# Cross attention, feed-forward and a second attention on one core: the first feed-forward product as seven block products

## The chip, the cores and the metric

The kernel runs on one core of a Trainium2 chip. The metric is the device time in microseconds (us). TensorE multiplies matrices, VectorE (DVE in the profile), ScalarE (ACT) and GpSimd (POOL) work on what lies in the on-chip memory (SBUF), and the first two of them also on TensorE's result banks (PSUM); SyncE (SP) issues most transfers.

## The reference

For each of 16 batches: x of 512 queries by 512 features, ctx of 120 keys by 512 features, eight heads of 16.

```python
Qh, Kh, Vh = heads(x @ W_q), heads(ctx @ W_k), heads(ctx @ W_v)
attn = softmax(Qh Kh^T / 4)
X = x + concat(attn Vh) @ W_o                # x1 in the kernel
h = relu(X @ w1.T + b1)                      # "up"
x2 = h @ w2.T + b2 + X                       # "down"
out = x2 + softmax(x2 ctx^T) ctx             # "late" attention
```

All is in float32. The kernel gets that precision from three matmuls on a rounded part (hi) and a rest (lo): hi hi, hi lo, lo hi.

## The kernel before

Features lie on partitions, so an activation is four chunks of 128 partitions by 512 queries. The work is a pipeline of two halves: in `step(pair, p)` batch b is in its late half (up, down, late attention) and batch a = b + 1 in its early half (ranks, scores, values, heads' merge, output projection, x1). A first step has no late half, step 0 (`first`) has its own order, a loop takes the middle ones, and the last steps have no next or no early half. There are 16 late halves in all.

Nothing is scheduled by a planner: each engine has its own order written out by hand, and semaphores join them, so an instruction that waits holds back all that stands behind it on its engine.

TensorE's order in a middle step: `rank(0..3)`, `up(0)`, `rank(4..7)`, `up(1)`, `late_transpose` of the previous batch, `transpose_maxima`, `up(2)`, `up(3)`, `score(0..5)`, output 0 of the previous batch, `score(6)`, `score(7)`, outputs 1 to 3, `weigh_values(0)` and `(1)`, `project_q` for the batch after, seven `down(n)`, four `project_out(c)`, `late_scores`. `up(f)` makes one chunk of 128 hidden features from four chunks of x1: 12 matmuls of 512 columns. `down` already is seven products of blocks of 256 by 256 (the scheme of Strassen and Winograd): factors of w2 (W11, S1, ...), sums of h's blocks, partial results u1 and u2 copied between banks by ScalarE (L686, L695), and each product 12 matmuls of 256 columns (L1332).

What the other engines do around it: ScalarE rounds x1 (L757), takes the late exponentials (L731), relu (L667), rounds the next x (L700), copies the maxima (L716), adds b2 to x1 (`bias_x1`, L705), eight exponentials (L724), `part_evens` (L743, L744: the even heads' sums and numerators into two buffers), rounds h (L681) and the keys (L749), rounds q, copies u1 and u2, and rounds attnT (L753). VectorE takes maxima (L910), normalises late probabilities (L970), forms and splits sums of h (L916, L919, L922, L928), adds outputs (L1016), merges the heads (L983, L988), inverts the sums (L996) and divides, splits attnT (L1011), and forms x2 and x1. `h_first` lies in attnT. GpSimd forms lo parts: of x1 (L581), of the next x (L525), of the later h sums (L536) and of the keys (L574). SP loads and stores.

At the start GpSimd also splits w1 (L547), sets memory for the values of groups 1 and 2 (L551), splits x (L525), clears k_stack (L563), which SP's `load_k(1, first_rows=True)` waits for, sums w2's blocks (L507 and on) and splits w2 (L519). In step 0 the exponentials wait for w2's last split.

## Time and profile before

| | us |
|---|---|
| median of three runs | 692.37 (689.18 to 693.05) |
| profiled execution | 692.49 |
| its span, first to last instruction | 690.7 |
| TensorE busy | 667.3 (97%) |
| VectorE, ScalarE, GpSimd busy | 484.9, 405.6, 320.5 |

The span is what the trace shows; the execution's own time has 1.8 us around it. A busy TensorE is not TensorE at its peak, since matmuls overlap and their ends are modelled: what one costs is read from start to start. The granted clock is full speed over nearly all of the span.

### The profile page before, as it was taken

How to read it: one execution, taken by the hardware profiler on the slowest of the kernel's cores; microseconds unless marked ns; L12 is line 12 of the kernel's file. 1: busy time of each engine (PE TensorE's matmuls, PEld its weight loads, DVE VectorE, ACT ScalarE, POOL GpSimd, SP SyncE). 2: the span in 40 equal slices, each digit the busy share in tenths (PEclk: the TensorE clock that was granted, in tenths of full speed). 3: DMA queues.
4: the chain of work that ended last, by engine and by line, in shares of the span. 5: the costliest groups of instructions: out<-in, count | busy, mean ns of one | idle time of the engine just before them, and what ended most of it. 6: DMA issues, size and time to landing. Idle time of an engine off the chain costs nothing.

```text
span 690.7 us, 12602 instructions
## 1 busy us (share of the span) xinstructions
PE 667.3 (97%) x4236; PEld 558.9 (81%) x4236; DVE 484.9 (70%) x745; ACT 405.6 (59%) x827; POOL 320.5 (46%) x254
## 2 busy tenths in 40 slices
PE   5999899999999999999999999999999999999996
PEld 4887687969888696988879697887969788797886
DVE  5584767758595775859587675958767696866754
ACT  5647648384664838465573837557383746628361
POOL 3839634435444443644543463444346345422530
PEclk9999999999999999999999999999999999999999
DMA  9886433526263352526245242724524262521011
GB/s 313 272 247 199 118 94 115 125 79 151 76 182 88 120 114 88 144 76 186 84 136 135 81 114 76 194 75 136 133 79 118 87 183 77 162 50 63 15 61 62
DMA packets 43216, 84.71 MB, mean 123 GB/s; under 512 B 11345, under 2 KB 23073, under 8 KB 39577
## 3 DMA queue, kind: packets, MB, share of 16 engines
q1 hardware_dynamic: 42761, 83.64, 41.7%
q10 hardware_dynamic: 432, 0.77, 0.3%
q8 instruction: 14, 0.23, 0.1%
q14 instruction: 9, 0.07, 0.0%
HBM read 50.96 MB, written 33.18 MB: 122 GB/s over the span
## 4 chain that ended last, share of the span: by engine, by line
PE 79%; ACT 7%; DMA 6%; DVE 2%; issue 2%; POOL 2%; SPq 1%; POOLq 0%; ACTq 0%; DVEq 0%
PE early L1332 12%; PE late L1132 10%; PE late L1332 9%; PE late L1134 9%; PE late L1133 9%; PE evens L1346 8%; DMA xT<-xT_dram 5%; PE early L1132 3%; PE early L1225 2%; PE evens L1275 2%; ACT x1T L705 2%; PE early L1133 2%; PE early L1134 2%; PE odds L1275 2%; PE early L1253 2%
## 5 line engine op out<-in xcount | busy, mean ns | idle before, releaser
L581 POOL TENSOR_TENSOR x1T_lo<-x1T,x1T_hi 128x512 fp32r<-128x512 f32 x64 | 79.6, 1271 | 86.7 <-ACT x1T_hi L757 86.7
L525 POOL TENSOR_TENSOR xT_lo<-xT,xT_hi 128x512 fp32r<-128x512 f32 x60 | 81.1, 1384 | 82.0 <-ACT xT_hi L700 82.0
L1132 PE MATMUL late<-x1T_hi,w1T_hi 128*128 128x512 f32 x256 | 102.0, 398 | 1.2 <-ACT hT L667 1.2
L1133 PE MATMUL late<-x1T_lo,w1T_hi 128*128 128x512 f32 x256 | 100.2, 392 | 0.0
L1134 PE MATMUL late<-x1T_hi,w1T_lo 128*128 128x512 f32 x256 | 100.0, 391 | 0.0
L536 POOL TENSOR_TENSOR hT_lo<-inv_sum,hT_hi 128x512 fp32r<-128x512 f32 x16 | 20.8, 1297 | 152.4 <-ACT hT_hi L681 152.4
L910 DVE TENSOR_REDUCE neg_max<-early 128x4 f32<-128x480 f32 x128 | 75.2, 651 | 7.9 <-PE early L1225 7.0
L757 ACT CAST x1T_hi<-x1T 128x512 fp32r<-128x512 f32 x64 | 39.3, 620 | 65.5 <-DVE x1T L1030 63.7
L1332 PE MATMUL early<-hT_hi,w_hi 128*128 128x256 f32 x256 | 72.8, 284 | 2.3 <-POOL hT_lo L536 2.3
L1332 PE MATMUL early<-hT_lo,w_hi 128*128 128x256 f32 x256 | 72.4, 283 | 0.0
L1332 PE MATMUL early<-hT_hi,w_lo 128*128 128x256 f32 x256 | 72.4, 283 | 0.0
L536 POOL TENSOR_TENSOR hT_lo<-hT,hT_hi 128x512 fp32r<-128x512 f32 x48 | 62.0, 1305 | 9.6 <-ACT hT_hi L681 9.4
L1346 PEld LDWEIGHTS evens<-late_keysT,x2T 128*128 128x128 f32 x496 | 57.8, 192 | 1.2
L667 ACT ACTIVATE hT<-late,b 128x512 f32<-128x512 f32 x64 | 44.2, 691 | 24.3 <-PE late L1134 24.2
L1346 PE MATMUL evens<-late_keysT,x2T 128*128 128x120 f32 x496 | 57.8, 275 | 0.0
L1132 PEld LDWEIGHTS late<-x1T_hi,w1T_hi 128*128 128x128 f32 x256 | 48.1, 188 | 11.6 <-ACT hT L667 2.4
L1332 PE MATMUL late<-hT_hi,w_hi 128*128 128x256 f32 x192 | 55.5, 289 | 2.0 <-DVE x2T L956 1.3
L1134 PEld LDWEIGHTS late<-x1T_hi,w1T_lo 128*128 128x128 f32 x256 | 48.1, 188 | 10.6
L996 DVE RECIPROCAL swapped_sum<-swapped_sum 128x256 f32<-128x256 f32 x32 | 55.7, 1741 | 0.1
L1133 PEld LDWEIGHTS late<-x1T_lo,w1T_hi 128*128 128x128 f32 x256 | 48.2, 188 | 8.3
L1332 PE MATMUL late<-hT_lo,w_hi 128*128 128x256 f32 x192 | 54.3, 283 | 0.0
L1332 PE MATMUL late<-hT_hi,w_lo 128*128 128x256 f32 x192 | 54.3, 283 | 0.0
(219 smaller groups left out, 1681.9 us busy)
## 6 DMA issues: line engine op xcount, KB each, us to landing
outT_dram<-x2T SPq DMA_DIRECT2D x64, 256.0 KB, 2.0
xT<-xT_dram SPq DMA_DIRECT2D x15, 1024.0 KB, 5.7
q_stack<-q_kept SPq DMA_DIRECT2D x30, 384.0 KB, 5.7
q_kept<-wo SPq DMA_DIRECT2D x30, 256.0 KB, 2.3
late_keysT<-ctxT_dram SPq DMA_DIRECT2D x17, 240.0 KB, 2.6
q_kept<-wq SPq DMA_DIRECT2D x15, 256.0 KB, 2.4
keys<-ctx_dram SPq DMA_DIRECT2D x16, 240.0 KB, 6.7
k_stack<-k_kept SPq DMA_DIRECT2D x30, 90.0 KB, 2.6
```

Of the source, the lines that this page charges most:

```text
L525: nc.gpsimd.tensor_tensor(xT_lo[:, c, :], xT[p][:, c, :], xT_hi[:, c, :].bitcast(fp32), SUB).then_inc(x_split, 1)
L536: nc.gpsimd.tensor_tensor(as_block(hT_lo[:, place, :]), h_whole[n], as_block(hT_hi[:, place, :]).bitcast(fp32), SUB).then_inc(h_late_split, 1)
L581: nc.gpsimd.tensor_tensor(x1T_lo[:, c, :], x1T[:, c, :], x1T_hi[:, c, :].bitcast(fp32), SUB).then_inc(x1_split, 1)
L667: nc.scalar.activation(hT[:, c, :], late[c % 2][:, :], ACT.Relu, bias=b1[:, c:c + 1]).then_inc(h_done, 1)
L757: nc.scalar.copy(x1T_hi[:, c, :], x1T[:, c, :]).then_inc(x1_rounded, 1)
L910: nc.vector.reduce_max(by_slot, scores, AX.X, negate=True).then_inc(max_done, 1)
L996: nc.vector.reciprocal(swapped_sum[:, HALVES[half]], swapped_sum[:, HALVES[half]]).then_inc(inv_swapped, 1)
L1132: nc.tensor.matmul(out, w_hi, m_hi, start=first and n == 0, stop=False)
L1133: nc.tensor.matmul(out, w_hi, m_lo, start=False, stop=False)
L1134: result = nc.tensor.matmul(out, w_lo, m_hi, start=False, stop=last and n == len(pairs) - 1)
L1332: result = nc.tensor.matmul(out, w[:, factor, cols], h[:, place, rows], start=not adds and m == 0 and c == 0 and k == 0, stop=c == 1 and k ...
L1346: last = nc.tensor.matmul(bank[:, n * KEYS:(n + 1) * KEYS], x2T[:, c, t * PART:(t + 1) * PART], late_keysT[:, c, :], start=c == 0 and n == ...
```

## The change

The up product becomes seven block products as down is: w1 gets four sums (formed by GpSimd, as w2's) and is split as seven factors; x1's blocks get their sums: x1_first by VectorE, third (T3), second (T2) and the last by GpSimd. `up(n)` for n from 0 to 6 takes the place of `up(f)`; partial results are copied by ScalarE between banks (`copy_up_u1`, `copy_up_u2`) and into `up_side` in SBUF; VectorE takes relu of block h11 and adds `up_side` to two blocks, and ScalarE takes relu of three blocks, each as two halves. `part_evens` writes straight into head_sum and attnT, and the merge adds in place; as attnT is also h_first, `part_evens` now waits for h_first's split. `bias_x1` moves behind the rounds of the keys. The late transposes move to another bank and the maxima's to early[1]. x is loaded as two halves. Group 3 of the keys is loaded later, behind `load_k` and w1's last split; three splits of w2's sums go from GpSimd to VectorE, the sum and one split of w2 move ahead.

```diff
+UP_PRODUCTS = [(W11, 0, 0, False), (S1, 1, 1, False), (S2, 2, 2, True), (W12, 0, 0, True),
+               (S3, 3, 3, True), (S4, 1, 2, True), (W22, 2, 3, True)]
...
+        x1_whole = [queries_of(x1T, 0, 0), x1_first, x1_third, x1_second, queries_of(x1T, 1, 0), queries_of(x1T, 1, 1), x1_second]
+        up_banks = [late[0], late[1], odds, late[1]]
...
@@ SP @@
             load_k(1, first_rows=True)
+            sp.wait_ge(w1_split, 7)
+            load_group(3, range(3))
             keep_v(1)
             sp.wait_ge(pv_mm, 2)
             sp.dma_start(w2T, w2T_d).then_inc(w2_loaded, 16)
...
@@ GpSimd @@
+                def sum_x1(n):
+                    if n == 1:
+                        pool.wait_ge(x1_done, CHUNKS * a + 4)
+                        pool.wait_ge(x1_summed, 3 * a + 1)
+                        nc.gpsimd.tensor_tensor(x1_third, queries_of(x1T, 1, 1), queries_of(x1T, 0, 1), SUB).then_inc(x1_summed, 1)
+                    else:
+                        pool.wait_ge(x1_summed, 3 * a + 2)
+                        nc.gpsimd.tensor_tensor(x1_second, x1_third, queries_of(x1T, 0, 0), ADD).then_inc(x1_summed, 1)
                 if not has_late:
-                    for c in range(CHUNKS):
-                        pool.wait_ge(w1_rounded, c + 1)
-                        nc.gpsimd.tensor_tensor(w1T_lo[:, c, :], w1T[:, c, :], w1T_hi[:, c, :].bitcast(fp32), SUB).then_inc(w1_split, 1)
+                    sum_w1()
+                    for n in range(3):
+                        split_w1(n)
+                    sum_last_w1()
+                    for n in range(3, 7):
+                        split_w1(n)
...
+                if has_late:
+                    split_x1(3, b)
+                    split_x1(4, b)
+                    sum_last_x1()
+                    split_x1(2, b)
+                    split_x1(5, b)
+                    split_x1(6, b)
                 if first:
...
+                    for n in (0, 2, 6):
                         split_w2(n)
                 if has_early and has_next:
                     split_x(a + 1, p)
                 if not has_late:
                     pool.wait_ge(score_mm, HEADS)
                     nc.gpsimd.memset(k_rank.bitcast(fp32), 0.0).then_inc(rows_set, 1)
                     sum_w2()
-                    pool.wait_ge(pv_mm, 2)
-                    for j in range(2):
-                        nc.gpsimd.memset(v_home[3][j], 1.0).then_inc(group_ones_set, 1)
+                    split_w2(1)
+                    sum_last_w2()
...
                 if has_early:
-                    for c in range(CHUNKS):
...
+                    split_x1(0, a)
+                    sum_x1(1)
+                    sum_x1(2)
+                    split_x1(1, a)
...
@@ ScalarE @@
                 def part_evens():
                     act.wait_ge(pv_mm, 2 * a + 1)
+                    if has_late:
+                        act.wait_ge(h_split, 3 * b + 2)
+                    nc.scalar.activation(head_sum[:, :], evens[:, :], ACT.Identity, scale=pair_rows[:, 1:2]).then_inc(even_sum_done, 1)
+                    nc.scalar.activation(attnT[:, :], evens[:, :], ACT.Identity, scale=pair_rows[:, 0:1]).then_inc(even_numer_done, 1)
...
@@ ScalarE, the step without a late half @@
                     round_group_k(1)
+                    for n in range(3, 6):
+                        round_w1(n)
                     for i in range(4, HEADS):
                         exp(i)
                     part_evens()
+                    round_w1(6)
...
@@ ScalarE, the other steps @@
+                copy_up_u1()
+                round_x1(4, b)
                 if not first:
                     late_exps(b - 1)
-                relu(0)
...
+                copy_up_side()
+                round_x1(5, b)
+                if has_next and not first:
+                    round_x(0)
+                copy_up_u2()
+                round_x1(6, b)
+                if has_early:
                     copy_maxima()
                 if not first:
                     round_late_probsT(b - 1)
...
+                    round_x(1)
+                relu(0)
                 round_h(0)
+                relu(1)
+                if has_early:
+                    for i in range(4):
                         exp(i)
+                relu(2)
+                if has_early:
+                    for i in range(4, HEADS):
+                        exp(i)
+                round_h(1)
+                if has_early:
+                    part_evens()
                 round_h(2)
                 round_h(3)
...
                 round_keys()
+                bias_x1()
                 if has_next:
                     round_q(a + 1, late[0])
                 copy_u1()
...
@@ VectorE, behind the eight maxima @@
+                relu_h11()
+                sum_up(0)
                 if not first:
                     split_late_probsT(b - 1)
+                sum_up(1)
                 split_h(0)
...
+                for n in range(3):
+                    sum_h(n)
+                if has_early:
+                    if not first:
+                        out(b - 1, 0)
+                    split_h(1)
+                    if not first:
+                        for c in range(1, CHUNKS):
+                            out(b - 1, c)
...
                 merge_heads()
...
@@ VectorE, behind x2 @@
+                for c in range(3):
                     x1(c)
+                sum_x1(0)
+                x1(3)
...
@@ TensorE @@
+            def block_product(bank, w_hi, w_lo, factor, m_hi, m_lo, place, adds):
+                for m in range(2):
+                    out = as_block(bank[:, :])[:, m, :]
+                    for c in range(2):
+                        cols = slice(c * 256 + m * PART, c * 256 + (m + 1) * PART)
+                        rows = slice(c * 256, (c + 1) * 256)
+                        for k, (w, x) in enumerate([(w_hi, m_hi), (w_hi, m_lo), (w_lo, m_hi)]):
+                            result = nc.tensor.matmul(out, w[:, factor, cols], x[:, place, rows], start=not adds and m == 0 and c == 0 and k == 0,
+                                                      stop=c == 1 and k == 2, skip_group_check=True)
+                return result
...
+                def up(n):
+                    factor, place, bank, adds = UP_PRODUCTS[n]
...
+                    pe.wait_ge(x1_split, 7 * b + n + 1)
+                    if n == 2:
+                        pe.wait_ge(up_u1_copied, b + 1)
+                    if n == 4:
+                        pe.wait_ge(up_u2_copied, b + 1)
+                    if n == 6:
+                        pe.wait_ge(up_summed, 2 * b + 1)
+                    block_product(up_banks[bank], w1_hi, w1_lo, factor, x1T_hi, x1T_lo, place, adds).then_inc(up_mm, 1)
...
                 up(0)
+                up(1)
                 if has_early:
                     for i in range(4, HEADS):
                         rank(i)
-                up(1)
+                up(2)
+                up(3)
                 if not first:
                     late_transpose(b - 1)
                 if has_early:
                     transpose_maxima()
-                up(2)
-                up(3)
+                for n in range(4, 7):
+                    up(n)
```

## Rows read from the trace of the kernel before

**Rows 1.** Timeline, TensorE, one step (start us, us, engine, line, operation, count).

```profile
328.07 0.40 PE L1132 MATMUL early<-attnT_hi,wo_hi 128*128 128x512 f32 x1
...
335.29 0.40 PE L1132 MATMUL late<-x1T_hi,w1T_hi 128*128 128x512 f32 x1
...
338.09 1.06 PE L1225 MATMUL early<-k_stack,q_stack 112*128 112x240 f32 x8
...
338.99 0.40 PE L1132 MATMUL late<-x1T_hi,w1T_hi 128*128 128x512 f32 x1
...
341.72 0.60 PE L1356 MATMUL odds<-ident,late_norm 128*120 128x128 f32 x4
...
348.15 0.73 PE L1253 MATMUL early<-q_stack,k_score 49*120 49x512 f32 x4
...
357.51 0.28 PE L1332 MATMUL early<-hT_hi,w_hi 128*128 128x256 f32 x1
...
358.94 0.28 PE L1332 MATMUL early<-hT_hi,w_hi 128*128 128x256 f32 x1
...
367.63 0.40 PE L1132 MATMUL early<-attnT_hi,wo_hi 128*128 128x512 f32 x1
```

**Rows 2.** Timeline, ScalarE, the same step (in brackets: idle before, ended by).

```profile
335.27 0.36 ACT L731 ACTIVATE late_probs<-evens,late_neg_max 128x120 f32<-128x120 f32 x1 [2.91 <-DVE late_neg_max L963]
...
345.20 2.56 ACT L705 ACTIVATE x1T<-x1T,b 128x512 f32<-128x512 f32 x4
...
352.30 1.14 ACT L724 ACTIVATE probs<-early 120x512 f32<-120x512 f32 x2
...
353.91 0.69 ACT L743 ACTIVATE even_sum<-evens,pair_rows 128x512 f32<-128x512 f32 x1 [0.47 <-PE evens L1275]
...
356.10 0.62 ACT L749 CAST keys_hi<-keys 120x512 fp32r<-120x512 f32 x1
...
359.14 0.57 ACT L686 COPY late<-early 128x512 f32<-128x512 f32 x1 [0.85 <-PE early L1332]
```

**Rows 3.** Timeline, VectorE, the same step.

```profile
338.51 2.35 DVE L910 TENSOR_REDUCE neg_max<-early 128x4 f32<-128x480 f32 x4 [0.24 <-PE early L1225]
...
345.94 1.79 DVE L916 TENSOR_TENSOR attnT<-hT 128x512 f32<-128x512 f32 x1
...
352.10 0.68 DVE L919 TENSOR_TENSOR inv_sum<-hT 128x512 f32<-128x512 f32 x1
...
354.86 0.75 DVE L983 SCALAR_TENSOR_TENSOR swapped_sum<-odds,pair_rows,even_sum 128x512 f32<-128x512 f32 x1 [0.28 <-PE odds L1275]
...
365.90 0.75 DVE L1011 TENSOR_TENSOR attnT_lo<-attnT,attnT_hi 128x256 fp32r<-128x256 f32 x2
```

**Rows 4.** Timeline, GpSimd, the same step.

```profile
330.49 4.97 POOL L581 TENSOR_TENSOR x1T_lo<-x1T,x1T_hi 128x512 fp32r<-128x512 f32 x4 [5.55 <-ACT x1T_hi L757]
...
345.37 1.82 POOL L525 TENSOR_TENSOR xT_lo<-xT,xT_hi 128x512 fp32r<-128x512 f32 x1
```

**Rows 5.** Timeline, GpSimd, the start.

```profile
19.34 4.99 POOL L547 TENSOR_TENSOR w1T_lo<-x2T,w1T_hi 128x512 fp32r<-128x512 f32 x4 [2.14 <-ACT w1T_hi L653]
...
24.39 3.00 POOL L551 MEMSET x2T<- 120x512 f32 x4
...
32.41 0.90 POOL L563 MEMSET k_stack<- 112x960 f32 x1
...
43.90 1.28 POOL L507 TENSOR_TENSOR probs<-probs 128x512 f32<-128x512 f32 x1 [10.59 <-DMA probs<-w2T_dram]
```

**Rows 6.** Timeline, SyncE's queue, the start.

```profile
33.39 0.82 SPq L363 DMA_DIRECT2D k_stack<-k_kept  x2
...
37.55 0.44 SPq L424 DMA_DIRECT2D probs<-w2T_dram  x1
```

**Rows 7.** Timeline, ScalarE, the start.

```profile
34.24 0.69 ACT L743 ACTIVATE even_sum<-evens,pair_rows 128x512 f32<-128x512 f32 x1 [1.41 <-PE evens L1275]
...
67.80 2.06 ACT L724 ACTIVATE probs<-early 120x512 f32<-120x512 f32 x4 [1.48 <-PE early L1253]
```

More of the change, by code:

```diff
@@ L650, in _ @@
             round_group_k(0)
-            act.wait_ge(w1_loaded, 16)
-            for c in range(CHUNKS):
-                nc.scalar.copy(w1T_hi[:, c, :], w1T[:, c, :]).then_inc(w1_rounded, 1)
+            for n in range(3):
+                round_w1(n)
             copy_group_v(0)
@@ L683, in copy_u1 @@
                 def copy_u1():
+                    if has_early and not first:
+                        act.wait_ge(out_done, CHUNKS * b)
+                    act.wait_ge(h_done, 3 * b + 3)
                     act.wait_ge(down_mm, 7 * b + 1)
@@ L734, in round_late_probsT @@
                 def round_late_probsT(n_late, half=None):
-                    bank = odds if half is None else half_banks[half][1]
+                    bank = evens if half is None else half_banks[half][1]
                     width = len(TILES_OF[half]) * PART
@@ L775, in step @@
                     round_group_k(3)
[L776 to L777 removed]
+                    for n in range(4):
+                        round_x1(n, a)
                     copy_group_v(3)
@@ L833, in step @@
                     round_attn(1)
-                    for c in range(CHUNKS):
-                        round_x1(c)
+                    for n in range(4):
+                        round_x1(n, a)
                 else:
@@ L973, in split_late_probsT @@
                 def split_late_probsT(n_late, half=None):
-                    bank = odds if half is None else half_banks[half][1]
+                    bank = evens if half is None else half_banks[half][1]
                     queries, width = QUERIES_OF[half], len(TILES_OF[half]) * PART
@@ L1120, in step @@
                 x2(3)
-                for c in range(CHUNKS):
+                for c in range(3):
                     x1(c)
+                sum_x1(0)
+                x1(3)
                 late_maxima()
@@ L1233, in transpose_maxima @@
                     pe.wait_ge(max_done, HEADS * (a + 1))
+                    bank = early[1] if has_late else evens
                     for t in range(TILES):
-                        last = nc.tensor.transpose(evens[0:HEADS, t * PART:(t + 1) * PART], neg_max[:, t, :], ident[:, :])
+                        last = nc.tensor.transpose(bank[0:HEADS, t * PART:(t + 1) * PART], neg_max[:, t, :], ident[:, :])
                     last.then_inc(maxT_mm, 1)
@@ L1324, in down @@
                         pe.wait_ge(x2_done, CHUNKS * b + 2)
-                    for m in range(2):
-                        out = as_block(down_banks[bank][:, :])[:, m, :]
-                        for c in range(2):
-                            cols = slice(c * 256 + m * PART, c * 256 + (m + 1) * PART)
-                            rows = slice(c * 256, (c + 1) * 256)
-                            passes = [(w2_hi, hT_hi), (w2_hi, hT_lo), (w2_lo, hT_hi)]
-                            for k, (w, h) in enumerate(passes):
-                                result = nc.tensor.matmul(out, w[:, factor, cols], h[:, place, rows], start=not adds and m == 0 and c == 0 and k == 0,
-                                                          stop=c == 1 and k == 2, skip_group_check=True)
-                    result.then_inc(down_mm, 1)
+                    block_product(down_banks[bank], w2_hi, w2_lo, factor, hT_hi, hT_lo, place, adds).then_inc(down_mm, 1)
                 def late_scores(chunks, half=None):
@@ L1352, in late_transpose @@
                 def late_transpose(n_late, half=None):
-                    bank = odds if half is None else half_banks[half][1]
+                    bank = evens if half is None else half_banks[half][1]
                     pe.wait_ge(late_norm_done, n_late + 1 + (half or 0))
@@ L1454, in step @@
                 if has_next:
-                    if first:
-                        pe.wait_ge(h_done, CHUNKS * b + 3)
-                    else:
-                        pe.wait_ge(out_done, CHUNKS * b)
+                    if not first:
+                        pe.wait_ge(out_done, CHUNKS * (b - 1) + 1)
                     project_q(a + 1, late[0])
```

288 lines of the change are left out of this document (168 added, 120 removed).

## The prediction

> **What bounds it now.** I read the page's busy shares and slices first: TensorE is far the busiest engine, evenly over the span. Then the timeline of each engine over one step from the middle (batch of the stage called late), and last the start, up to the first exponentials of step 0. On TensorE [rows 1] the step runs from one first output projection (328.07) to the next (367.63): 39.56 us. Three stretches make it up: 7.22 us from there to the first matmul of the up product (335.29), 12.86 us to the first score (348.15), 19.48 us to the next output projection. No row of them has an idle mark, so TensorE's own time sets the step. The reader should also see who is only just in time. ScalarE ends its exponentials at 352.30 + 1.14 = 353.44 (I call this E) and copies u1 until 359.71 [rows 2], while the third down product starts at 357.51 + 2 x 1.43 = 360.37 [rows 1]: 0.66 us to spare. VectorE merges the heads from 354.86 without a break to the split of attnT, done at 366.65 [rows 3]: 0.98 us ahead of the projection that needs it. So two other chains stand within 1 us of setting the step.
>
> **TensorE's part.** Twelve 512-column matmuls take 2.80 us (335.29 to 338.09) and 2.73 us (338.99 to 341.72); twelve of 256 columns, one block product, take 358.94 - 357.51 = 1.43 us [rows 1]. Up goes from 48 wide ones to seven block products: about 11.05 to 10.0 us. That saves 1.0 us a step, 16 us in sixteen, if nothing else moves. By the Trainium skill's "TensorE: Matmul & The Clock Gate", section "Wait — 56ns, not 53.3ns?", matmuls follow each other by columns at 2.4 GHz plus about 2.5 ns; by that 48 wide ones would take 10.4 us, the 84 narrow ones 9.2 us, and the sum would be 19 us saved. The rows show slower starts, so the 16 stands.
>
> **Up to the scores.** GpSimd takes 4.97 us for four operations of this size, so 1.25 each [rows 4]. It now does seven x1 splits where four stood, and three sums, 1.3 each: 7.6 us more a step, in one queue. Its first split waits for ScalarE's round of chunks 0 and 1, so it starts at about -4.2 (times from here are from the first up matmul); third, second and the split of x1_first follow, and the last is done at 1.4 to 2.1 (VectorE's new x1_first, 0.7, falls beside GpSimd's split; the upper end is one of them waiting for the other). The second product, ready at 1.43, stands 0 to 0.7. Later splits come every 1.25 us and the products every 1.43, so they keep up. The weak place is the maxima's transpose after the fourth product. ScalarE now copies u1 of up (0.57 [rows 2], after the first product, so 1.65 to 2.2), rounds a block (0.6) and only then does the late exponentials, which began at 335.27, at 0, before [rows 2]: four of 0.36, so until 4.15. VectorE's late normalisation follows, then the second four maxima, 2.35 us [rows 3]. GpSimd works without a break there; a VectorE operation with both inputs in SBUF took 1.79 us where GpSimd was at work (345.94, beside the GpSimd row of 345.37 to 347.19) against 0.68 at 352.10 where it was not [rows 3, 4], so the normalisation ends between 5.0 and 6.05 and the maxima at 7.35 to 8.4. TensorE reaches their transpose at 4 x 1.43 + 0.9 (ranks, 338.09 to 338.99) + 0.45 = 7.1 to 7.8. Transpose 0.35, three products 4.3, 0.1 to the scores: they begin at 12.1 to 13.2 against 12.86. I take 12.8: the saving is spent on this wait. By the Trainium skill's "SBUF — State Buffer", section "SBUF: two separate sides", such a VectorE operation and one of GpSimd lock each other out for the whole instruction; by that the upper end would hold and the step would lose 0.35 here. The trace agrees where it shows one (1.79 for 0.68). The other new operations of this stretch I cost at nothing. VectorE's relu of h11 in two halves of 256 columns is not in the trace: each lies between 0.37 (two splits of that width in 0.75, 365.90 [rows 3]) and 0.68 for 512. It runs under the fifth product (1.43); the sum that the seventh product waits for (0.7) runs under the sixth; the sum for the odds bank runs under the seventh and four scores. ScalarE's copies of u2 and of the side block, three more rounds and the half-width relus are some 3.3 us more a step, done while TensorE is at the fourth to seventh product; copy_up_side's wait for the stored q is over long before (the store follows E). If this cover went, each would cost at most its own 0.4 to 0.7. Score 0 also needs the maxima's small transfer, whose landing no row shows: between nothing and 4 us after ScalarE's copy, which ends at 8.3 to 9.5, so at worst it comes 0.3 late; I take none.
>
> **From E to the projection.** Scores to E is the same work (5.29 before; relu of two halves in place of one, 0.15 more, lies in slack): I keep it. After E the order is new. The round of h_first comes behind the last exponential: 0.55. VectorE splits it, 0.7: E + 1.3. Only then may part_evens start, since it writes into attnT, which is h_first. Before, it started at E + 0.47 and the rounds of h and of the keys were done at 356.72, E + 3.28 [rows 2], 2.8 us of work: now E + 4.1. bias_x1, 2.56 us [rows 2], stood in slack ahead of the scores and now stands here: E + 6.65. Round of q and copy of u1, 0.57 each: E + 7.8. The third down product could start at E + 6.93: it stands 0.9. The block for the fourth is rounded only behind that copy (0.6) and split by GpSimd (1.3): E + 9.7, where the product could start at 7.8 + 1.43 = 9.25: 0.45 more. Bounds: 0.6 if ScalarE's operations close up at 0.5 each, 1.9 if the split of h_first waits for a GpSimd operation too. VectorE: the three later outputs (0.6 each) stand behind that split, so the merge starts at E + 3.1, not E + 1.42; with its 11.8 us and 0.4 for the later q it ends at E + 15.3, and the projection is at 353.44 to 367.63 = E + 14.19 plus 1.35 = E + 15.5. Both chains thus give 1.1 to 1.35; I take 1.2. In sum a step goes from 39.56 to 40.7: +1.1, with bounds -0.15 (-0.75 and +0.6) and +2.2 (0.3 and 1.9). Fourteen whole steps: +15.4 (-2 to +31).
>
> **The start.** GpSimd is free at 19.34 - 2.14 = 17.2 [rows 5]. In place of four splits of w1 (4.99) it does four sums and seven splits. The last round of w1 stands on ScalarE behind part_evens of the first batch, whose first half begins at 34.24 [rows 7], and behind three more rounds (1.6): about 37.7, split by 39. Then the memsets (3.0), which ended at 27.39, the four splits of x (5.0) and the memset of k_stack, which began at 32.41 [rows 5], now about 47. SP waits for that memset before load_k (33.39 [rows 6]); queued behind it are the late loads of group 3 (three issues, 1.4), keep_v and then the load of w2, issued 4.16 after load_k before and 4.8 now: 52 in place of 37.55. It lands 43.90 - 37.55 = 6.35 later, 58.4. Behind it in GpSimd's queue: three sums (3.9), a w2 split and sum moved forward (2.5), four x1 operations (5.1), six more (7.6), three w2 splits (3.8): 81.3. Exponential 0 of step 0 waits for these; it began at 67.80 [rows 7]. So +13.5, which already holds step 0's products; bounds +10 (load landing in 4.5, rounds early) to +16 (transfer late or locked). SP's new wait for the last split of w1 costs nothing, since the memset that SP waits for just ahead comes later in GpSimd's queue; without that cover it would be over at 39. x in two loads is one SP issue more (about 0.4, SP being idle there) and the same bytes; the heads' sums merged in place are the same operations, and their price is the wait counted after E. Dropping the last memsets of v saves GpSimd 1.0, which I leave as part of the bound. The last batch: 0, within 1.
>
> **Sum.** The profiled execution took 692.49 (span 690.7), the median is 692.37; they stand as one. 692.5 + 13.5 + 15.4 = 721.4, so 721.
>
> **Rivals.** One: ScalarE is in time. If E comes early enough, or its operations close up, that u1 is copied before E + 6.93, every step keeps TensorE's 1.0: 692.5 + 13.5 - 16 = 690. With the start at its low end, 10, this ends at 686.5, faster; it decides once a step gains 1 us and the start costs under 12.5. For it: the chain misses by 0.9 only. Against it: bias_x1 alone is 2.56. Two: the start hides its cost, since TensorE had work of its own there, and the steps lose as forecast: 692.5 + 15.4 = 708. Against it: GpSimd's chain from the w2 load to the exponentials has no gap. Three: the port is contended for at every step as at 345.94, the upper end of +2.2: 692.5 + 13.5 + 31 = 737. Four: neither chain matters and TensorE alone decides: 692.5 - 16 = 676.5.
>
> **Chances.** Forecast 0.62; one 0.11 (same 0.06, faster 0.05); two 0.12; three 0.11; four 0.04. Half a per cent, 3.5 us, is what a measurement here tells from no change. So slower 0.85, same 0.06, faster 0.09. The range takes in the forecast with its bounds, two and three, from 701 to 738, and leaves out one and four, and a little of the rest.
>
> **What would show it.** Right: the first exponential of step 0 near 81, w2's load issued near 52; in a middle step TensorE waits at the third down product for ScalarE's copy L686 (about 0.9) and at the fourth for GpSimd, and at the maxima's transposes for VectorE; steps of about 40.7. Wrong: steps under 39 with TensorE unbroken, a first exponential before 75, or waits of TensorE for GpSimd inside the up products, which I have put at 0 to 0.7 for the second and at none for the others.

## The result and the profile after

The changed kernel takes 743.36 us (median of 4 runs, 743.01 to 743.60) against 692.62 us before, run beside it on the same chip: a ratio of 1.0742, 95% interval 1.0713 to 1.0772. The forecast was 721 us, range 701 to 738: slower, as forecast, but +51 us and not +28.5. The profiled execution of the changed kernel took 743.49 us (span 741.7), 51.0 more than the one before.

I split these 51.0 us at the first score matmul of each step, which the timeline of TensorE shows fifteen times (before: first at 67.27, last at 627.35; after: 84.88 and 673.80):

| part | before | after | difference | forecast |
|---|---|---|---|---|
| up to the first score of step 0 | 67.27 | 84.88 | +17.6 | +13.5 |
| fourteen steps between scores, mean | 40.01 | 42.07 | 14 x 2.06 = +28.8 | 14 x 1.1 = +15.4 |
| from the last first score to the end of the span | 63.4 | 67.9 | +4.6 | 0 |

Every step after the third now lasts 42.10 to 42.17 us, where steps before lay between 39.43 and 41.08. The one step that the prediction was read from [rows 1] was a short one, 39.56: against it a step grew by 2.56, against the mean by 2.06. That is luck for the forecast, some 6 us of it.

TensorE's timeline over one middle step of the changed kernel (answers to [rows 1]; the brackets give the idle time before the instruction and what ended it):

```profile
336.73 0.72 PE L1432 MATMUL early<-q_stack,k_score 49*120 49x512 f32 x4
...
349.70 0.36 PE L1309 MATMUL late<-hT_hi,w_hi 128*128 128x256 f32 x1 [0.73 <-DVE hT_lo L1087]
...
351.58 0.39 PE L1309 MATMUL early<-hT_hi,w_hi 128*128 128x256 f32 x1 [0.22 <-POOL hT_lo L583]
...
357.09 0.36 PE L1309 MATMUL late<-hT_hi,w_hi 128*128 128x256 f32 x1 [0.93 <-DVE x2T L1113]
...
358.59 0.40 PE L1296 MATMUL early<-xT_hi,wo_hi 128*128 128x512 f32 x1
...
365.81 0.28 PE L1309 MATMUL late<-x1T_hi,w_hi 128*128 128x256 f32 x1
...
374.01 0.60 PE L1412 MATMUL early<-ident,neg_max 128*8 128x128 f32 x4 [0.91 <-DVE neg_max L1043]
...
378.85 0.72 PE L1432 MATMUL early<-q_stack,k_score 49*120 49x512 f32 x4
```

Four idle marks stand where there were none: at the third, fourth and seventh down products and at the maxima's transposes, 0.73 + 0.22 + 0.93 + 0.91 = 2.79 us. Over the whole span the list of waits (total us, times, longest) has them at the top:

```profile
PE early L1412 <- DVE neg_max L1043: 12.9, 14, 1.0
PE late L1309 <- DVE x2T L1113: 11.2, 12, 0.9
PE late L1309 <- DVE hT_lo L1087: 9.5, 13, 0.7
...
PE early L1401 <- DMA q_stack<-q_kept: 6.3, 1, 6.3
PE late L1309 <- ACT late L802: 4.7, 3, 3.0
PE early L1309 <- POOL hT_lo L583: 4.0, 16, 0.7
```

ScalarE in that step (answers to [rows 2]). The exponentials end at 340.85 + 1.14 = 341.99, which is E here. The even heads' sums start at E + 1.33 behind the wait for VectorE's split, the biases at E + 4.04, the copy of u1 ends at E + 7.56:

```profile
340.85 1.14 ACT L845 ACTIVATE probs<-early 120x512 f32<-120x512 f32 x2
...
343.32 0.69 ACT L867 ACTIVATE head_sum<-evens,pair_rows 128x512 f32<-128x512 f32 x1 [0.82 <-DVE hT_lo L1087]
...
346.03 2.56 ACT L821 ACTIVATE x1T<-x1T,b 128x512 f32<-128x512 f32 x4
...
348.96 0.59 ACT L802 COPY late<-early 128x512 f32<-128x512 f32 x1
```

VectorE (answers to [rows 3]): the merge starts at E + 2.95, a split takes 1.68 us, the second x2 block is done at 356.94 = E + 14.95, the attnT split at 357.61; later the normalisation takes 1.51 us ahead of the second four maxima:

```profile
342.53 0.69 DVE L1087 TENSOR_TENSOR hT_lo<-attnT,hT_hi 128x512 fp32r<-128x512 f32 x1 [1.41 <-ACT hT_hi L794]
...
344.94 0.74 DVE L1140 SCALAR_TENSOR_TENSOR head_sum<-odds,pair_rows,head_sum 128x512 f32<-128x512 f32 x1
...
347.92 1.68 DVE L1087 TENSOR_TENSOR hT_lo<-hT,hT_hi 128x512 fp32r<-128x512 f32 x1
...
356.26 0.68 DVE L1113 TENSOR_TENSOR x2T<-late,x2T 128x512 f32<-128x512 f32 x1
356.86 0.75 DVE L1165 TENSOR_TENSOR xT_lo<-attnT,xT_hi 128x256 fp32r<-128x256 f32 x2
...
370.18 1.51 DVE L1127 TENSOR_TENSOR late_norm<-late_probs,late_inv 128x480 f32<-128x480 f32 x1
371.61 2.34 DVE L1043 TENSOR_REDUCE neg_max<-early 128x4 f32<-128x480 f32 x4
```

GpSimd beside them (answers to [rows 4]):

```profile
347.75 1.29 POOL L648 TENSOR_TENSOR keys_lo<-keys,keys_hi 120x512 fp32r<-120x512 f32 x1
...
369.88 1.29 POOL L611 TENSOR_TENSOR head_sum<-x1T,head_sum 128x512 f32<-128x512 f32 x1
```

Both long VectorE operations begin inside a GpSimd operation and end 0.5 to 0.6 us after it: the split at 349.60 (GpSimd 347.75 + 1.29 = 349.04), the normalisation at 371.69 (369.88 + 1.29 = 371.17).

The start, GpSimd (answers to [rows 5]):

```profile
44.22 0.90 POOL L638 MEMSET k_stack<- 112x960 f32 x1
59.05 1.28 POOL L537 TENSOR_TENSOR probs<-probs 128x512 f32<-128x512 f32 x1 [13.93 <-DMA probs<-w2T_dram]
...
81.17 4.20 POOL L550 TENSOR_TENSOR w_lo<-probs,w_hi 128x512 fp32r<-128x512 f32 x3
```

The start, SyncE's queue (answers to [rows 6]), and ScalarE's first exponentials of step 0 (answer to [rows 7]):

```profile
45.20 0.82 SPq L389 DMA_DIRECT2D k_stack<-k_kept  x2
...
47.00 1.37 SPq L365 DMA_DIRECT2D hT<-ctxT_dram  x3
...
49.39 0.59 SPq L452 DMA_DIRECT2D probs<-w2T_dram  x1
...
61.18 0.78 SPq L404 DMA_DIRECT2D q_stack<-q_kept  x2
```

```profile
85.45 2.07 ACT L845 ACTIVATE probs<-early 120x512 f32<-120x512 f32 x4
```

The memset that load_k waits for, and load_k, come 11.8 us later than before; w2's load is issued at 49.39 and lands 9.66 us later (6.35 before [rows 5, 6]); the first exponential starts 17.65 us later than in [rows 7].

### The profile page after: what moved, and what is told of

Its sections match the earlier page's. It is cut to its first block, busy times and chain, and to the rows that moved or that the text cites. A ratio compares the mean times of both kernels' runs of the same rounds, so it can differ in the third digit from the quotient of the medians.

```text
span 741.7 us, 14446 instructions
## 1 busy us (share of the span) xinstructions
PE 670.9 (90%) x4812; PEld 586.4 (79%) x4812; DVE 561.2 (76%) x828; ACT 452.1 (61%) x958; POOL 455.1 (61%) x352
## 4 chain that ended last, share of the span: by engine, by line
PE 37%; DVE 27%; ACT 15%; issue 10%; POOL 7%; DMA 2%; DVEq 1%; SPq 1%; ACTq 0%; POOLq 0%
PE late L1309 13%; PE evens L1517 7%; ACT probs L845 6%; DVE head_sum L1150 5%; DVE neg_max L1043 4%; PE odds L1309 3%; ACT late_probs L852 3%; DVE hT_lo L1087 3%; DVE attnT L1161 2%; DVE x2T L1170 2%; DVE x2T L1113 2%; POOL x1T_lo L595 2%; PE early L1401 2%; PE early L1309 2%; ACT hT_hi L794 1%
## 5 line engine op out<-in xcount | busy, mean ns | idle before, releaser
L595 POOL TENSOR_TENSOR x1T_lo<-x1T,x1T_hi 128x512 fp32r<-128x512 f32 x48 | 67.7, 1411 | 115.0 <-ACT x1T_hi L889 115.0
L1309 PE MATMUL late<-x1T_hi,w_hi 128*128 128x256 f32 x320 | 93.2, 291 | 3.1 <-DVE hT L1062 2.0
L1309 PE MATMUL late<-x1T_lo,w_hi 128*128 128x256 f32 x320 | 91.1, 285 | 0.0
L1309 PE MATMUL late<-x1T_hi,w_lo 128*128 128x256 f32 x320 | 90.9, 284 | 0.0
L1309 PEld LDWEIGHTS late<-x1T_hi,w_hi 128*128 128x128 f32 x320 | 61.7, 193 | 4.0 <-issue 2.2
L1309 PEld LDWEIGHTS late<-x1T_lo,w_hi 128*128 128x128 f32 x320 | 61.8, 193 | 0.0
L1309 PEld LDWEIGHTS late<-x1T_hi,w_lo 128*128 128x128 f32 x320 | 61.6, 193 | 0.0
L1309 PEld LDWEIGHTS late<-hT_hi,w_hi 128*128 128x128 f32 x192 | 36.7, 191 | 30.3 <-issue 18.4
L1309 PEld LDWEIGHTS early<-hT_hi,w_hi 128*128 128x128 f32 x256 | 49.4, 193 | 8.9 <-POOL hT_lo L583 7.3
L1150 DVE RECIPROCAL head_sum<-head_sum 128x256 f32<-128x256 f32 x32 | 55.7, 1740 | 0.1
```

The source lines that it names most:

```text
L595: nc.gpsimd.tensor_tensor(as_block(x1T_lo[:, place, :]), x1_whole[n], as_block(x1T_hi[:, place, :]).bitcast(fp32), SUB).then_inc(x1_split, 1)
L1150: nc.vector.reciprocal(head_sum[:, HALVES[half]], head_sum[:, HALVES[half]]).then_inc(inv_swapped, 1)
L1309: result = nc.tensor.matmul(out, w[:, factor, cols], x[:, place, rows], start=not adds and m == 0 and c == 0 and k == 0, stop=c == 1 and k ...
```

## The experiments

The first four each change one place, to learn which wait decides. Theory A: ScalarE's late copy of u1 holds the step, as the prediction had it for the third product. Theory B: VectorE's chain from the split of h_first to the second x2 block holds it. Theory C: SyncE's queue is what the start loses.

**The biases left out.** `bias_x1()` and VectorE's wait for it are removed, so b2 isn't added.

```diff
                 round_keys()
-                bias_x1()
...
-                    dve.wait_ge(x1_biased, CHUNKS * (b + 1))
```

> The changed kernel without bias_x1 and the wait on it (b2 is left out of the result). Theory A, ScalarE's late copy of u1 sets the step: the 2.56 us behind the exponentials go, the third down product stands no longer, a step loses 1.0 to 1.4, so 743.4 - 13 x 1.2 = about 728. Theory B, VectorE's chain from the split of h_first over the three outputs and the merge to the second x2 block sets it, which the seventh down product waits for: that chain is not behind bias_x1, so at most 0.4 a step and 738 to 743.

Measured: 739.35 us, ratio 1.0691 (1.0657 to 1.0725). ScalarE is 2.56 us a step ahead, and a step is 42.00 instead of 42.12: theory A falls. The third product still waits 0.68 us, for VectorE's split. The wait of the seventh grew from 0.93 to 1.31 us, so that it starts 20.24 us behind the first score, 20.36 in the changed kernel. Most of the 4 us that the run gained lie behind the last first score, 65.0 us instead of 67.9: see the end, below.

**The row products first.** VectorE's three later outputs go ahead of its split of h_first.

```diff
                     if not first:
-                        out(b - 1, 0)
-                    split_h(1)
-                    if not first:
-                        for c in range(1, CHUNKS):
+                        for c in range(CHUNKS):
                             out(b - 1, c)
+                    split_h(1)
```

> The changed kernel with VectorE's outputs 1 to 3 of the batch before ahead of the split of h_first, in the 1.4 us in which it stood idle. Theory B: the merge starts 1.2 us earlier, the seventh down product too: 743.4 - 13 x 1.2 = about 728. Theory A: the copy of u1 comes no earlier, so 743, within 2.

Measured: 732.92 us, 1.0599 (1.0566 to 1.0633); 41.25 a step. The seventh product's wait is gone, but the third now waits for ScalarE, whose sums start behind the later split:

```profile
PE late L1307 <- ACT late L802: 17.7, 15, 3.0
```

So with VectorE's chain shortened, theory A's wait comes next, 1.04 us in a middle step.

**The second x2 block earlier.** It goes ahead of the second swap and divide, and the seventh product waits for that block alone.

```diff
                 if has_next:
                     begin_side()
+                    x2(1)
                 swap_inverses(1)
                 divide(1)
                 x2(0)
-                x2(1)
+                if not has_next:
+                    x2(1)
...
-                        pe.wait_ge(x2_done, CHUNKS * b + 2)
+                        pe.wait_ge(x2_done, CHUNKS * b + (1 if has_next else 2))
```

> The changed kernel with the x2 block that the seventh down product waits for taken ahead of the second swap and divide on VectorE; the end of VectorE's chain at the split of attnT stays where it is. Theory B in its narrow form, the wait sits at the seventh product and not at the projection: the 0.93 us there go, 743.4 - 13 x 0.9 = about 732. If VectorE's chain held TensorE at the projection, as forecast, or theory A holds: 741 to 744.

Measured: 733.24 us, 1.0604 (1.0570 to 1.0637); 41.29 a step. No operation was made shorter or left out; one of 0.68 us is done 1.4 us earlier (E + 13.5). That took 0.83 of the step: theory B, and within it the place at which the chain meets TensorE. What is left of the chain is the attnT split, as the prediction had it: it ends at 395.53, TensorE's projection starts at 395.58, E + 15.7 here.

**The load of w2 first.** In SyncE's queue it and group 3's loads go ahead of `load_k`, which waits for the memset of k_stack.

```diff
+            sp.wait_ge(pv_mm, 2)
+            sp.dma_start(w2T, w2T_d).then_inc(w2_loaded, 16)
+            sp.wait_ge(w1_split, 7)
+            load_group(3, range(3))
+            keep_v(1)
             sp.wait_ge(group_k_kept[0], 48)
             load_k(1, first_rows=True)
-            sp.wait_ge(w1_split, 7)
...
```

> The changed kernel with SP's load of w2, the late group 3 and keep_v ahead of load_k, whose wait is for GpSimd's memset. Theory C, the start's loss is SP's queue: w2 is issued near 37 in place of 49.4, lands before GpSimd wants it at 45.1, the first exponential of step 0 comes 9 to 13 earlier than 85.45: 731 to 734. Theory D, it is GpSimd's added operations themselves: 3 at most, 740 to 743.

Measured: 732.86 us, 1.0611 (1.0575 to 1.0647). Theory C holds: the load is issued at 34.76, the first score comes at 74.03 instead of 84.88, and the steps are as in the changed kernel, 42.10. So 10.9 of the start's 17.6 us are this queue.

**The late exponentials first.** On ScalarE, `late_exps(b - 1)` goes ahead of `copy_up_u1()` and `round_x1(4, b)`.

> ScalarE forms the late heads' exponentials ahead of the copy of x1's half tile and of its last rounding, instead of behind them; nothing else differs from the changed kernel. Theory B (VectorE's chain of the second half of the step is what costs) has a second place on its list: in the changed kernel the four transposes of the maxima wait 0.91 us a step for neg_max, which follows the late normalisation (1.51 us there, 0.66 before) and its exponentials. With the exponentials earlier that wait should go: 0.9 x 13 steps = 12, a time of 731 us. Rival D: the stretch is only as long as the matmuls and the later copy of x1 (about 1.2 us later) that it then waits for; what the transposes gain, the second product of x1 or the third block product loses: no change, 741 to 745 us.

Measured: 728.92 us, 1.0518 (1.0501 to 1.0536); 41.05 a step, and no wait for neg_max in the list. Rival D falls: what the transposes gain, the products of x1 don't lose.

**These four together.**

> Four edits together: the three later row products of VectorE ahead of its split of h, the second x2 block ahead of the second swap (and TensorE waiting for that block alone), the load of w2 at the head of SyncE's queue, and the late exponentials ahead of the copy of x1. If they are independent places, the gains add: 743.4 - 10.4 - 10.1 - 10.5 - (0 to 12) = 700 to 712 us; but the row products and the x2 block both shorten the same wait, that of the seventh down product (0.93 us a step), which can be given back only once: then 743.4 - 10.4 - 10.5 - (0 to 12) = 710 to 722 us. Theory B expects the second, with the third down product's wait for ScalarE's copy of u1 as what is left a step. Theory A (ScalarE's late copies decide) expects no more than 725 us, with all of the remainder at that wait.

Measured: 729.85 us, 1.0542 (1.0525 to 1.0560): no better than the exponentials alone, worse than each expectation. Steps of 41.47, and three of fourteen of 42.6 to 42.8, with one large wait in each (TensorE, ScalarE, VectorE of one step; E = 329.19 + 1.15 = 330.34):

```profile
339.25 0.35 PE L1309 MATMUL late<-hT_hi,w_hi 128*128 128x256 f32 x1 [1.96 <-ACT late L802]
```

```profile
332.88 0.69 ACT L867 ACTIVATE head_sum<-evens,pair_rows 128x512 f32<-128x512 f32 x1 [2.04 <-DVE hT_lo L1087]
```

```profile
327.29 1.77 DVE L1078 TENSOR_TENSOR inv_sum<-hT 128x512 f32<-128x512 f32 x1
...
332.10 0.68 DVE L1087 TENSOR_TENSOR hT_lo<-attnT,hT_hi 128x512 fp32r<-128x512 f32 x1
```

VectorE comes to the split of h_first at E + 1.76 (E + 0.54 in the changed kernel), because three row products stand ahead of it and a sum ahead of them took 1.77 instead of 0.68. ScalarE's sums wait 2.04 us for it, and everything behind them on ScalarE is late at the third product. Three of the four waits of the changed kernel are gone (the fourth product's, of 0.2 us, stays in most steps), and the wait that the merge in place added has taken their place. The three longer steps are those in which the granted clock fell behind this wait: after the product at 339.25 it was 0.50 from 341 to 343 and 0.74 from 343 to 345.

**The merge apart.** ScalarE writes the even sums into two planes of the probabilities' tile that are free by then, and doesn't wait for the split of h_first; VectorE's second merge waits for that split instead.

```diff
-                    if has_late:
-
-                        act.wait_ge(h_split, 3 * b + 2)
-                    nc.scalar.activation(head_sum[:, :], evens[:, :], ACT.Identity, scale=pair_rows[:, 1:2]).then_inc(even_sum_done, 1)
+                    even_sum, even_numer = (probs[:, 2, :], probs[:, 4, :]) if has_late else (head_sum[:, :], attnT[:, :])
+                    nc.scalar.activation(even_sum, evens[:, :], ACT.Identity, scale=pair_rows[:, 1:2]).then_inc(even_sum_done, 1)
```

> The merge in place alone is undone: ScalarE writes the even heads' sum and numerator into two planes of the probabilities' tile, which are free by then, and waits no longer for VectorE's split of h; VectorE's second merge waits for that instead. Theory B (the chain of VectorE from the split of h on decides): ScalarE's part is no longer late, but VectorE still stands in the split of h first, so the chain is no shorter than 0.0 to 0.3 us a step: 739 to 743.5 us. Theory A (ScalarE's wait of 0.82 us ahead of part_evens, and with it the bias and the copy of u1, decides): 0.8 x 15 = 12 less, 731 us.

Measured: 730.17 us, 1.0535 (1.0517 to 1.0552); 41.20 a step. The number is theory A's, the mechanism is neither's. TensorE's only down waits left are 0.22 and 0.93, and the profile of VectorE and GpSimd says why the third product doesn't wait (E = 338.42):

```profile
341.37 0.74 DVE L1139 SCALAR_TENSOR_TENSOR head_sum<-odds,pair_rows,probs 128x512 f32<-128x512 f32 x1
...
344.34 0.77 DVE L1085 TENSOR_TENSOR hT_lo<-hT,hT_hi 128x512 fp32r<-128x512 f32 x1
```

```profile
343.26 1.30 POOL L648 TENSOR_TENSOR keys_lo<-keys,keys_hi 120x512 fp32r<-120x512 f32 x1
```

VectorE merges at E + 2.95, as in the changed kernel. But ScalarE's roundings are earlier, so GpSimd's three operations are too, and the last ends at 344.56, soon after VectorE's split starts: the split takes 0.77, not 1.68. The 0.91 us between them is the whole gain of the step (0.92).

**All four and the merge apart.**

> The four edits together and the merge in place undone as well. With the row products first, VectorE's merge waited 0.81 us for ScalarE's even sums, which wait for the split of h, and the third down product 1.04 us for ScalarE's copy of u1; without the wait ahead of the even sums both should shrink by about 0.8 us: theory A for this state of the kernel: 0.8 x 15 = 12 us below the kernel with the four edits. Rival E: with the copy of u1 earlier the third product waits for VectorE's split of u1 or the fourth for GpSimd's split of its half tile (0.23 us of waiting now), and only 0.2 to 0.4 us a step come back: 3 to 6 us below it.

Measured: 695.98 us, 1.0055 (1.0038 to 1.0072), 33.9 below the four edits without it. Steps of 39.33; one idle mark is left in a middle step (TensorE):

```profile
364.98 0.39 PE L1310 MATMUL early<-hT_hi,w_hi 128*128 128x256 f32 x1 [0.21 <-POOL hT_lo L583]
```

Rival E falls. The gain is far above theory A's 12, since the third product's 1.96 us went, and the slow stretches behind it.

**Three without the row products.** The x2 block, w2's load and the exponentials; VectorE's outputs stay behind the split. Theory G: a step is TensorE's own time, taken as the 39.33 us above, and the sum of its waits.

> The four edits without the first of them (the row products stay behind VectorE's split of h): the x2 block ahead of the second swap, the load of w2 first, the exponentials first. Theory G (a step lasts TensorE's own 39.33 us and the sum of its waits, and the four edits together fell short because the row products put the split of h, and with it ScalarE's even sums, bias and copy of u1, 1.9 us too late): here the waits that stay are those of the third and fourth down product, 0.73 and 0.22 us: 40.3 us a step, 743.4 - (42.12 - 40.3) x 14 - 10.5 = 707 us. Rival: it was the earlier exponentials or the earlier x2 block that pushed ScalarE's copy: then no better than the four edits, 727 to 731 us.

Measured: 711.88 us, 1.0295 (1.0261 to 1.0329); 40.31 a step against 40.3 expected. The waits are those that were to stay:

```profile
PE late L1311 <- DVE hT_lo L1087: 9.6, 13, 0.7
...
PE early L1311 <- POOL hT_lo L583: 3.9, 15, 0.7
```

So the row products were what spoiled the four together, by way of the merge in place: with the merge apart they did no harm. The sum agrees less well than it looks: the 39.33 already hold 0.21 us of GpSimd's wait, so that it should give 40.1. (The total is 5 us above the 707, 3 of them since the first score comes at 77.05, not 74.03.)

**The start in order.** Added to the five edits: GpSimd splits x of the second batch ahead of W1's last four blocks, and VectorE takes two of GpSimd's last three splits of W2.

```diff
                     sum_last_w1()
+                    split_x(1, p)
                     for n in range(3, 7):
                         split_w1(n)
```

> The kernel with the four edits and the merge apart, and two edits at the start alone: GpSimd splits x of the second batch ahead of the last four blocks of W1 (its queue stood empty for 5.2 us there, waiting for ScalarE's rounds, and TensorE later waited 1.74 and 0.21 us for that split of x and did the next products at half clock), and two of GpSimd's three last splits of W2 go to VectorE, to its empty stretch ahead of the maxima. Theory (the start and step 0 cost is work put ahead of what TensorE needs, not the amount of it): TensorE's wait and the slow products behind it go (1.82 + 2.2 us), and so do the two waits of step 0 for the first exponentials (1.74, and 0.5 of 2.00 that the kernel before had as 1.52): 696.0 - 6 = 690 us. Rival F: the splits of W1 or the x1 splits then come later and hold the first rank or up products instead (w1's last split is due by the up product at 59.9): no more than 1 to 2 us come back, 694 to 695 us. Places after step 0 are unchanged by either.

Measured: 691.49 us, 1.0021 (1.0003 to 1.0038): 0.03 to 0.38% above the kernel before, so level with it and not faster. First score at 70.43, step 0 40.02 instead of 41.99. 4.5 of the expected 6 us came; the up product now waits 1.27 us for a split of x1.

**The biases behind the copy of u1**, in every step, added to this.

> The same, and ScalarE's four biases of x1 (2.6 us) behind its copy of u1 and the rounding of the third half tile instead of ahead of them. In the middle steps TensorE has no wait left there, so nothing is expected; in the last feed-forward, where the third down product waits 2.08 us for that copy, 2.0 us come back: 2 us below the kernel with the start edits, some 688 us by the theory, which is 0.6 per cent below the kernel before (the change is then faster than before once its places are in order). Rival: the later bias holds VectorE's corner sum, which waits for it, and behind it the divide: the step grows by 0.3 to 0.8 us, 4 to 11 us more than the kernel with the start edits.

Measured: 699.44 us, 1.0119 (1.0094 to 1.0144): the rival holds, by another door. Steps of 39.98; TensorE waits for ScalarE's copy of u2 and for GpSimd's splits. Behind the last first score it takes 64.5 instead of 67.3 us.

```profile
PE early L1312 <- POOL hT_lo L583: 9.7, 17, 0.9
...
PE late L1312 <- ACT late L811: 5.7, 14, 0.4
```

**Three more at the two ends**: these biases in the last two feed-forwards alone (the steps with no next batch), the query rows loaded ahead of the keys, W2's sums rounded and split earlier.

> The kernel with the start edits, and three more: in the last feed-forward alone ScalarE's biases stand behind its copy of u1 (the kernel that did this in every step took 0.65 us more a step, and 2.8 us less behind its last scores: 64.5 instead of 67.3); SyncE loads the query rows ahead of the first keys (TensorE's first rank of step 0 waits 2.05 us for these rows); and ScalarE rounds three of W2's sums 5 us earlier, so that VectorE splits two of them in an empty stretch between the maxima, away from GpSimd's x1 splits, which took 1.72 to 1.78 us instead of 1.29 beside them (TensorE waits 1.27 us for one). Theory: 691.5 - 2.8 - (1 to 3.3) = 685.4 to 687.7 us, 0.4 to 0.7 per cent below the kernel before. Rival: the rank's wait is of the transfers' own time and stays, and the earlier splits hold the second maxima: 691.5 - 2.8 + (0 to 1) = 688.7 to 689.7 us, no difference from the kernel before that can be told.

Measured: 690.25 us, 0.9981 (0.9962 to 1.0001), beside 691.78 for the kernel before. The last part is 64.5 us as hoped; the first score came at 72.61, later than 70.43: the up product's wait is gone, but the first rank still waits, 2.32 us (2.05 before; the profile names nothing that ended it), and the scores now wait 2.40 us for the maxima's transfer. No kernel here beats the one before by more than the measurement can tell.

## Why the prediction missed

The sum forecast +28.9 and the trace shows +51.0. Of the 22.1 us between them 13.4 lie in the steps, 4.1 at the start and 4.6 at the end. The upper bounds of the sum, 16 and 31, add to 739.5 and not to the 738 of the range; the time lies above both.

**Held.** From the scores to E: 5.26 us, 5.29 before. The even sums behind the split of h_first, E + 1.33 (E + 1.3 forecast); the merge at E + 2.95 (3.1); the copy of u1 at E + 7.56 (7.8); the third product at E + 7.71 (7.8), the fourth at E + 9.59 (9.7); the attnT split at E + 15.62 (15.3).

**The failed step: "Both chains thus give 1.1 to 1.35; I take 1.2".** From E to the projection took 358.59 - 341.99 = 16.60, which is +2.41 on 14.19. As far as the fourth product the account held: TensorE had lost 1.21 there (9.59 on 8.38), 1.35 forecast. The other 1.2 come at the seventh. The chain of VectorE was timed to 0.3 us, but it was laid against the projection, which needs the attnT split and had 0.98 us to spare. It meets TensorE earlier: the seventh down product needs the second x2 block, with a product of 1.43 us still to come. In the kernel before that block and that product (VectorE, then TensorE) stood so:

```profile
365.30 0.68 DVE L956 TENSOR_TENSOR x2T<-late,x2T 128x512 f32<-128x512 f32 x1
```

```profile
366.14 0.34 PE L1332 MATMUL late<-hT_hi,w_hi 128*128 128x256 f32 x1
```

365.98 against 366.14: 0.16 us, and not even that was to spare. In thirteen steps of the changed kernel TensorE waits for this block, and the product starts 0.14 to 0.15 us after its end; in fifteen steps of the kernel before the two lie 0.14 to 0.16 apart. So what the chain lost TensorE lost too. The prediction's own delay of the chain (15.3 - 13.2) would have given 2.1 a step. The block came 2.41 late, at E + 14.95 for E + 12.54: 1.53 of it stood in front of the merge, and the rest came behind it, where the split took 1.68 us and a divide 1.42 in place of these:

```profile
357.84 1.02 DVE L928 TENSOR_TENSOR hT_lo<-hT,hT_hi 128x512 fp32r<-128x512 f32 x1
...
362.17 0.98 DVE L1007 TENSOR_TENSOR attnT<-attnT,inv_sum 128x256 f32<-128x256 f32 x1
```

The experiments show it: the earlier x2 block alone takes 0.83 of the step, and leaving out 2.56 us of ScalarE takes 0.12.

**The named waiter.** The third product was to wait 0.9 for ScalarE's copy. It waits 0.73, for VectorE's split, which ends 0.10 before the product starts; the copy ends 0.15 before it. Both are late there, so mending ScalarE alone returned 0.05 of it. Rival three (contention at every step) was on this track with its price of 2.2 a step, but not its account: the split of h_first, which it had wait for GpSimd, took its 0.69 us, and two other VectorE operations ahead of a wait of TensorE are stretched, the split for the third product by 0.9 and the normalisation by 0.85 us, which before stood so:

```profile
337.61 0.66 DVE L970 TENSOR_TENSOR late_norm<-late_probs,late_inv 128x480 f32<-128x480 f32 x1
```

By the Trainium skill's "SBUF — State Buffer", section "SBUF: two separate sides", a VectorE operation with two inputs in SBUF and a GpSimd operation that reads SBUF shut each other out for the whole of it. The rows agree in both places: the normalisation of 1.51 us, like the split of 1.68, ends just behind GpSimd's operation, and the split is 0.77 where GpSimd's chain lies 0.9 earlier.

**Up to the scores.** 13.04 against 12.8 forecast and 12.86 before. The wait was where the prediction had it (0.91 at the maxima's transposes, normalisation at the upper end, 1.51), so the saving was spent. Without that wait, with all five edits, the stretch is 390.40 - 378.40 = 12.00: TensorE's own saving is 0.86, where the rows gave 1.0. By the Trainium skill's "TensorE: Matmul & The Clock Gate", section "Wait — 56ns, not 53.3ns?", an estimate from columns at 2.4 GHz plus about 2.5 ns a matmul is 1.2; the measured saving is further from that than from the rows. No kernel here comes near rival four's 676.5: with no wait marked but one of 0.21, a step is 39.33, 0.68 below the mean of before, 9.5 us in fourteen. From the scores to the projection it takes 371.06 - 351.06 = 20.00 there, against 19.48 in the step of [rows 1], which gives part of the saving back.

**The start.** +17.6 for 13.5, in the term of the w2 load and what follows it. The load was issued earlier than forecast (49.39 for 52) but took 9.66 us for 6.35, behind the loads of group 3; in the run that issues it ahead of them it landed 6.4 after its issue. GpSimd's chain from there to the last split took 85.37 - 59.05 = 26.3 instead of 22.9: 1.91 us of waiting for a rounding and stretched operations.

The first score, by which the table is divided, waits for none of these splits. TensorE came to it late by another way: 6.29 us for the query rows, which were behind the same queue, and 2.01 at the seventh up product for a sum of VectorE's. That sum stood behind three splits of w2's sums, which the change had moved to VectorE and the forecast had put at nothing:

```profile
76.73 5.03 DVE L1047 TENSOR_TENSOR w_lo<-probs,w_hi 128x512 fp32r<-128x512 f32 x3
```

```profile
83.28 0.36 PE L1309 MATMUL late<-x1T_hi,w_hi 128*128 128x256 f32 x1 [2.01 <-DVE hT L1062]
```

The first score starts at 84.88 and the last split ends at 85.37, so either way alone would have held the first exponential.

**The end.** "The last batch: 0, within 1" cost 4.6. In the last two feed-forwards no query projection of a next batch stands between, and the third product waits 3.01 and 1.01 us for ScalarE's copy behind the biases. Behind the first of these waits the granted clock was 0.50 from 688 to 690. With the merge apart the two waits are 2.08 and 1.02, and with the biases moved there alone 2.8 us came back.

**Not settled.** Of the start, 3.2 us (70.43 against 67.27) are left in the best ordering tried. The last kernel tried to be rid of the waits for the x1 split and for the query rows at once; the first went, the first rank still waits, and a third wait came. Whether an order without all of them exists is not shown.

## What to carry to other kernels

Lay a delayed chain against each consumer that it meets on the way, not against its end: the slack that counts is the smallest one, here nothing in the middle and not 0.98 at the end. Waits of a bound engine in one step add up (39.33 + 0.73 + 0.93 + 0.91 = 41.9 of 42.12, the fourth product's wait being in the 39.33), but the edits that remove them don't, as each moves other work. Sharing a buffer to save space adds a wait across engines, and what undoing it returns depends on what else is late: 0.9 us a step alone, by way of GpSimd's earlier operations, and 2.1 once the rest was in order.

## What the hardware showed besides

After TensorE's wait of 6.29 us at the start the eight ranks took 2.03 us, 1.07 later. The view by stretches (TensorE, weight load, VectorE, ScalarE, GpSimd busy us with counts, granted clock, DMA share, GB/s) shows the clock at its lower level of 1.2 GHz there, and at 2.4 again in the stretch from 74 on:

```profile
68.00:70.00 2.00, 1.89 (x9) 1.92 (x10) 1.10 (x2) 0.99 (x2) 1.92 (x3) 0.50 1.19 296
70.00:74.00 4.00, 4.00 (x25) 4.00 (x25) 1.25 (x3) 3.91 (x11) 2.09 (x3) 0.66 1.15 328
74.00:78.00 4.00, 4.00 (x36) 3.96 (x35) 3.54 (x5) 2.21 (x4) 4.00 (x4) 1.00 0.75 278
```

So a stall there costs more than its length. In the steps of the changed kernel, where the waits are of 0.2 to 1.0 us, the granted clock stayed at 1.00. With the four edits together each step has a wait of some 1.96 us; behind it the clock fell to 0.50 for two us in three steps of fourteen, which lasted 42.6 to 42.8 us, and not in the others, of 41.5. Why in these three is not shown.
